# A graph network kernel: the count's Sign loop unrolled, the degrees' inverse roots split, and a later place for two sets of raw rows

### What is the reference?

```python
h = jnp.maximum(_layernorm(x), 0.0)
deg = segment_sum(ones(E), src, N)                     # first layer
dis = where(deg > 0, deg ** -0.5, 0.0)
w = where(src == dst, 0.0, dis[src] * edge_weight * dis[dst])
x = x + segment_sum(w[:, None] * h[dst], src, N) + (dis * dis)[:, None] * h
h = jnp.maximum(_layernorm(x), 0.0)
f = silu(edge_attr_50 @ We1 + be1) @ We2 + be2         # second layer
agg = segment_sum(h[src] * f, dst, N)
x = x + silu(agg @ Wn1 + bn1) @ Wn2 + bn2 + h
```

### What does the change do?

ScalarE's loop over 13 turns of three groups is written out as 39 groups. The inverse roots and what follows from them are worked out for the first 120 columns at the end of the count block, and for the other 271 at the start of VectorE's node block, ahead of its first group; `degrees_set` tells GpSimd and ScalarE. GpSimd asks for 64 raw rows early and 8 behind each batch of coefficients, where it was 67, then 2, then 7; 148 rows come before the edge layer where it was 144, and group 1 of the edge layer fetches none where it fetched 4. ScalarE's `x_norm(2)` moves from behind group 0's sums to behind group 1's.

```diff
--- before.py
+++ after.py
@@ -44,12 +44,13 @@
 X_RUNS = ((3, 0, 2), (8, 2, 2))
 XT = len(X_AT)
 X_TILES = (NG - 1) * XT
-X_EARLY, X_LATE, X_BATCH = 67, 2, 7
-X_MORE = (4, 4)
+X_EARLY, X_BATCH = 64, 8
+X_MORE = (4, 0)
 X_NODES = X_TILES - sum(X_MORE)
 KEPT, REFILLED = 16, 8
 DEEP = KEPT + REFILLED
 ZW = 132
+FIRST_DEGREES = RING * K
 EPS = 1e-5
 MAGIC = float(0x5F3759DF)
 NEWTON = 3
@@ -136,6 +137,16 @@
                     steps.link(e.tensor_scalar(t, t, -0.5, 1.5, ALU.mult, ALU.add))
                     steps.link(e.tensor_tensor(y, y, t, ALU.mult))
 
+        def degrees(cols, some, room):
+
+
+            d, root = d_all[:, cols], r_all[:, cols]
+            nc.vector.tensor_scalar(some, d, 1.0, None, ALU.min)
+            steps.link(nc.vector.tensor_scalar(d, d, 1.0, None, ALU.max))
+            rsqrt(nc.vector, steps, root, d, room)
+            nc.vector.tensor_tensor(s_all[:, cols], d, root, ALU.mult)
+            steps.link(nc.vector.tensor_tensor(dis_all[:, cols], some, root, ALU.mult))
+
         def layernorm_scale(e, steps, n, k, eps_d, st, small, scale):
 
 
@@ -242,10 +253,12 @@
             def pool_program(self, pool):
 
                 pool_steps.eng = pool
-                at, batches = X_EARLY + X_LATE, 2
+                at, batches = X_EARLY, 1
                 for g in range(0, NG, BATCH):
                     many, b = min(BATCH, NG - g), g % RING
                     pool.wait_ge(x_rows_asked, batches)
+                    if g == FIRST_DEGREES // K:
+                        pool.wait_ge(degrees_set, 1)
                     self.coefficients(nc.gpsimd, pool_steps, g, b, b // BATCH, many, K, P, "both" if g else "shift")
                     if g + BATCH < NG:
                         batches += fetch_x_rows(pool, at, X_BATCH)
@@ -268,6 +281,7 @@
         x_rows_stack = ctx.enter_context(ExitStack())
         x_rows = x_rows_stack.enter_context(nc.sbuf_tensor("x_rows", [P, X_TILES, D], F32))
         x_rows_in, x_rows_asked, x_more_in = sem("x_rows_in"), sem("x_rows_asked"), sem("x_more_in")
+        degrees_set = sem("degrees_set")
 
         def x_tile(h, m):
 
@@ -381,7 +395,6 @@
                 fetch_x_rows(pool, 0, X_EARLY)
                 pool.wait_ge(x_rows_asked, 1)
                 nodes_1.coefficients(nc.gpsimd, pool_steps, 0, 0, 0, BATCH, K, P, "scale")
-                fetch_x_rows(pool, X_EARLY, X_LATE)
 
 
             @block.vector
@@ -441,13 +454,9 @@
                 dve.wait_ge(hots_used, NG + 4)
                 steps.link(nc.vector.tensor_copy(q[:, :], sides[:, 0:T + 1]))
                 steps.link(nc.vector.tensor_tensor(q[:, :], q[:, :], sides[:, 1:T + 2], ALU.subtract))
-                steps.link(nc.vector.scalar_tensor_tensor(out=r[:, :], in0=q[:, :], scalar=0.5, in1=deg[:, 0:T + 1],
+                steps.link(nc.vector.scalar_tensor_tensor(out=d_all[:, :], in0=q[:, :], scalar=0.5, in1=deg[:, 0:T + 1],
                                                           op0=ALU.mult, op1=ALU.add))
-                nc.vector.tensor_scalar(t1[:, :], r[:, :], 1.0, None, ALU.min)
-                steps.link(nc.vector.tensor_scalar(d_all[:, :], r[:, :], 1.0, None, ALU.max))
-                rsqrt(nc.vector, steps, r_all[:, :], d_all[:, :], q[:, :])
-                nc.vector.tensor_tensor(s_all[:, :], d_all[:, :], r_all[:, :], ALU.mult)
-                steps.link(nc.vector.tensor_tensor(dis_all[:, :], t1[:, :], r_all[:, :], ALU.mult))
+                degrees(slice(0, FIRST_DEGREES), t1[:, 0:FIRST_DEGREES], q[:, 0:FIRST_DEGREES])
 
             @block.tensor
             def _(pe):
@@ -481,15 +490,14 @@
             def _(act):
 
                 act.wait_ge(edges_set, 1)
-                with act.Fori(0, NG // 3) as i:
-                    for b in range(3):
-                        g = i * 3 + b
-                        act.wait_ge(r_ready, g + 1)
-                        for m in range(ACT_K):
-                            at = K - ACT_K + m
-                            last = nc.scalar.activation(side_r[:, b, m, :], edges_r[:, :], ACT.Sign,
-                                                        scale=-1.0, bias=r_now[:, b, at:at + 1])
-                        last.then_inc(sides_ready, 1)
+                for g in range(NG):
+                    b = g % 3
+                    act.wait_ge(r_ready, g + 1)
+                    for m in range(ACT_K):
+                        at = K - ACT_K + m
+                        last = nc.scalar.activation(side_r[:, b, m, :], edges_r[:, :], ACT.Sign,
+                                                    scale=-1.0, bias=r_now[:, b, at:at + 1])
+                    last.then_inc(sides_ready, 1)
 
 
 
@@ -532,6 +540,9 @@
             def _(dve):
                 for b in range(OUT_RING):
                     nc.vector.memset(zt[:, b, :, D + 1:ZW], 0.0).then_inc(fill_set, 1)
+                many, scratch = T + 1 - FIRST_DEGREES, gt[:, OUT_RING - 1, :, :].rearrange("p k d -> p (k d)")
+                degrees(slice(FIRST_DEGREES, T + 1), scratch[:, 0:many], scratch[:, many:2 * many])
+                dve.sem_inc(degrees_set, 1)
 
                 def group(g, i, b, tiles, n):
                     if to := node_group_ahead(g, i, b, AHEAD):
@@ -554,6 +565,8 @@
             def _(act):
                 def group(g, i, b, tiles, n):
                     slot, cols = b % OUT_RING, bass.ds(g * K, tiles)
+                    if slot == OUT_RING - 1:
+                        act.wait_ge(degrees_set, 1)
                     act.wait_ge(stored[slot], uses(i, b) * 32 + 16)
                     nc.scalar.activation(zt[0:n, slot, 0:tiles, D], d_all[0:n, cols], ACT.Copy)
                     nc.scalar.activation(s_now[0:n, slot, 0:tiles], s_all[0:n, cols], ACT.Copy)
@@ -873,8 +886,10 @@
                             if len(unit) > head:
                                 last = nc.scalar.activation(sums[0:n, b, j + head, 0:D], rest_p[k][0:n, :], ACT.Copy)
                             last.then_inc(sums_ready, 1)
+                        if isinstance(g, int) and g < 2:
+                            x_norm(g + 1, 1 - b)
                         if isinstance(g, int) and g == 0:
-                            x_norm(1, 1)
+                            return
                         if with_x(g + 2):
                             x_norm(g + 2, b)
```

### What does the profiler show before the change?

One profiled execution on the slowest core, in us unless ns is written; L12 is line 12 of the kernel. 1 busy time (PEld: TensorE's weight loads), 2 busy tenths in 40 slices (PEclk: granted clock), 3 DMA queues, 4 the chain that ended last, 5 costly groups with the idle time before them and its releaser, 6 DMA issues. The chain is left out here.

```text
span 2886.5 us, 35365 instructions
## 1 busy us (share of the span) xinstructions
PE 1381.7 (48%) x6912; PEld 1072.9 (37%) x6912; DVE 1769.2 (61%) x7260; ACT 959.3 (33%) x2284; POOL 2290.0 (79%) x2035
## 2 busy tenths in 40 slices
PE   6400134455544555555345544554455445544298
PEld 4300133344433444444333333333333333323298
DVE  8899757667667676676365545554555455545165
ACT  7687501111110111111034433443343334333165
POOL 8677678888888888888768888888888888887597
PEclk9855567766777776667667777777777777777699
DMA  4199745555555555555455555555555555555599
GB/s 159 47 406 414 246 78 99 91 102 99 87 102 99 90 99 89 103 99 87 69 122 121 114 107 104 126 110 106 105 127 108 106 104 127 108 106 107 143 414 394
DMA packets 251632, 398.77 MB, mean 138 GB/s; under 512 B 39004, under 2 KB 174106, under 8 KB 251576
## 3 DMA queue, kind: packets, MB, share of 16 engines
q1 hardware_dynamic: 113976, 294.00, 28.8%
q0 software_dynamic: 137600, 104.17, 28.5%
HBM read 216.81 MB, written 170.72 MB: 134 GB/s over the span
## 5 line engine op out<-in xcount | busy, mean ns | idle before, releaser
L1102 POOL DMA_INDIRECT m_table<-sums,sums_at x391 | 626.3, 1602 | 145.0 <-issue 116.2
L713 POOL DMA_INDIRECT z_table<-sums,sums_at x391 | 633.1, 1619 | 134.0 <-issue 128.3
L907 PE MATMUL head_p<-got,same 128*128 128x128 f32 x2186 | 351.5, 335 | 453.6 <-DMA got<-g_table,gather_at 453.6
L1325 PE MATMUL part_sums<-u_room,message 128*128 128x128 f32 (+4 forms) x782 | 269.9, 495 | 568.8 <-DVE message L1188 568.7
L907 PEld LDWEIGHTS head_p<-got,same 128*128 128x128 f32 x2186 | 345.3, 250 | 478.3 <-DMA got<-g_table,gather_at 285.0
L1081 POOL DMA_INDIRECT u_room<-z_table,gather_at x391 | 386.5, 988 | 120.6 <-issue 115.3
L1325 PEld LDWEIGHTS part_sums<-u_room,message 128*128 128x128 f32 (+1 forms) x782 | 170.1, 231 | 717.2 <-issue 639.9
L921 PE MATMUL dis_p<-dis_all,x_hot 128*128 128x391 f32 x304 | 191.6, 805 | 305.8 <-DVE x_hot L805 305.8
L1236 ACT ACTIVATE u_room<-u_room,coef 128x128 f32<-128x128 f32 x391 | 154.7, 480 | 541.1 <-DVE coef L165 541.1
L690 POOL DMA_INDIRECT got<-g_table,gather_at x239 | 253.9, 1062 | 72.9 <-issue 69.2
L752 DVE SCALAR_TENSOR_TENSOR junk<-spread,key,before 128x128 bf16<-128x128 int32 (+4 forms) x391 | 237.1, 606 | 0.1
(11 more groups left out here) (173 smaller groups left out, 3153.2 us busy)
## 6 DMA issues: line engine op xcount, KB each, us to landing
z_table<-zt SPq DMA_DIRECT2D x39, 660.0 KB, 9.9
zr<-z_table SPq DMA_DIRECT2D x39, 660.0 KB, 7.5
rows_n<-in_x SPq DMA_DIRECT2D x39, 640.0 KB, 11.4
g_table<-gt SPq DMA_DIRECT2D x39, 640.0 KB, 9.9
spread<-in_src_by_tile SPq DMA_DIRECT2D x78, 320.0 KB, 3.8
m_table<-zeros SPq DMA_DIRECT2D x78, 320.0 KB, 4.3
mn<-m_table SPq DMA_DIRECT2D x39, 640.0 KB, 12.0
out<-u_room SPq DMA_DIRECT2D x39, 640.0 KB, 13.2
```

Source lines behind the costliest of these rows:

```text
L713: pool.indirect_dma_start(z_table[:, :], bass.IndirectOffsetOnAxis(sums_at[0:n, b, j:j + 1], axis=0), sums[0:n, b, j, :], None, compute_op ...
L907: last = nc.tensor.matmul(to, same[0:n, b, k, at:at + n], got[0:n, b, unit[later], :], start=(later == m), stop=(later == len(unit) - 1))
L1102: pool.indirect_dma_start(m_table[:, :], bass.IndirectOffsetOnAxis(sums_at[0:n, b, j:j + 1], axis=0), sums[0:n, b, j, :], None, compute_op ...
L1325: last = nc.tensor.matmul(part_sums[:, 0:cols], message[0:n, (b + k) % 2, later, :], same[0:n, b, at:at + cols], start=(later == len(part) ...
```

### How fast was the old version?

| what | value |
|---|---|
| median of 3 runs | 2885.13 us (2880.61 to 2886.77) |
| the profiled execution | 2888.19 us, span 2886.5 us |
| busy share of the span | POOL 79%, DVE 61%, PE 48%, ACT 33% |
| count block, 0 to 134.6 us | from 0 to 100 us: DVE 88.25, ACT 84.59, PE 65.60, POOL 82.52 us busy |
| node block, 134.7 to 335 us | 200 to 300 us: DMA share 1.02, 410 GB/s; DVE 92.31, ACT 81.62, POOL 72.45 us busy |
| start of the first edge layer | 336 to 382 us: POOL 36.86, DVE 33.19, PE 16.79, ACT 3.18 us busy |
| first edge layer, 600 to 800 us | POOL 164.32 us busy in 118 instructions, nearly all indirect issues with 0.30 us between them |

### What was expected?

It took GpSimd to end the count block, DMA to bound the node block and GpSimd to be saturated in the edge layer. Terms +0.5 + 3.5 - 5 = -1 us gave 2884 us, range 2874 to 2891.

### What happened to the run time?

The edit hardly moved the run time (+0.22%).

The changed kernel takes 2889.95 us (median of 13 runs, 2888.58 to 2891.73), the kernel before 2883.86 us (13 runs, 2880.61 to 2886.77): 6.1 us slower, ratio 1.0022, 95% interval 1.0014 to 1.0029. The profiled executions have spans of 2889.3 and 2886.5 us. The profiled execution of before (2888.19 us) lies 4.3 us above the median of its kernel's runs, so the spans of this pair of traces differ by 2.8 of the 6.1 us.

What follows compares the result with a forecast made beforehand.

Steps and rivals of the forecast that it cites:

- the case named for a slower end: GpSimd leaves the count 4 us later still and the edge layer's chain eats its gain: 2893 us; slower given 0.14.
- Table loads: Count block: ScalarE loads its table once instead of 13 times 1.28 us; VectorE sets the pace, its loop ending 9 us sooner.
- GpSimd's rows: Count block: one raw row per 2.2 us while VectorE runs unhindered, some 45 out at 101.6 us, other 19 taking 24 us.
- End of the count block: GpSimd done at about 134.5 us, where VectorE was at 133.8; block ends within 1 us of before, term +0.5 us.
- Roots in two parts: 271 columns moved to the node block cost VectorE some 5.4 us, 2.4 us of it idle before; first z rows 3 us later.
- Node block: Bound by DMA (share 1.02); later first z rows and 9 more raw rows lose 3 to 4 us, term +3.5 us.
- Edge layer: With 4 fetches fewer GpSimd gains 16 us at first; group 2's sums hang on VectorE and TensorE, about 5 us remain.

### Why was the prediction partly right and partly wrong?

The main cause: the count block ends with GpSimd, and a VectorE that no longer waits for ScalarE slows GpSimd down. With ScalarE's loop written out in the kernel before and nothing else changed, VectorE finished the block 7.9 us sooner, the next block began 11.6 us later (146.37 for 134.75 us), and the kernel took 2893.99 us where it had taken 2883.90. With 18 of the 64 early rows of the changed kernel taken off GpSimd (one plain transfer of as many bytes, though of other rows, in their place), its next block began at 121.87 us instead of 139.00 and it took 2874.56 us instead of 2889.95. The other parts of the change win back 4.0 of the 10.1 us that the loop alone costs.

The whole change was forecast at 2884 us, with a range of 2874 to 2891, most likely within 0.2% of before. It took 2889.95 us against 2883.86, which is 0.22% slower: inside the range, but slower clear of the noise (0.14 to 0.29%), where about 1 us of gain was the sum and "slower by over 0.2%" had been given 14%. That it lies inside the range is partly luck: the count block came out 3.75 us and the node block about 3 us worse than their terms, the edge layer about 3 us better. Of the case named for a slower end, GpSimd leaving the count 4 us later came true, and an edge layer without gain did not.

- Table loads: right. 13 loads of 1.28 us became one, and VectorE's loop became the pace at 2.20 us a group. The Trainium skill, "ScalarE activation tables: per-element evaluation and per-set limits", section "Table sets in the compiler and the runtime", says that the back end places table loads per block; the 13 loads of the loop's 13 turns, and the single one without the loop, agree.
- GpSimd's rows: right in mechanism and pace. One row per 2.2 us was forecast until about 101.6 us and one per 1.26 us behind it. The last row was forecast for about 126 us and its issue ended at 125.84; the scales ended at 133.24 us, 1.3 us before the forecast 134.5.
- End of the count block: this step failed, a term of +0.5 us that measured +4.25. "The block ends within 1 us of before" took GpSimd's last scale for the end. The next block began 5.76 us after it, at 139.00 us, 4.25 us later than before. The trace of before had this in it: GpSimd's last row issue ended at 128.76 us, and its next block began at 134.75 us, 5.99 us later. That gap was read as a wait for VectorE, which ended at 133.75 us; the two were nearly balanced. With the loop alone written out the gap was 5.99 us again, with VectorE done 20.58 us before.
- Roots in two parts: right in mechanism and size. The inverse roots of 271 columns, moved into the node block, were forecast to put the first z rows back by about 3 us; it was 3.65 us, and with all roots in the count the first z store came 3.8 us sooner, the count block was no longer, and the time was 3.2 us lower. Shortening VectorE's end of the block buys nothing while GpSimd ends it.
- Node block: under-sized, and its end misread. The block was taken as bound by DMA, with 3 to 4 us allowed for the roots and the nine more raw rows that are fetched there. The roots took 3.65, and 3.0 us more were lost by the start of the edge layer (7.9 us late at the first z store, 10.2 at the last, 10.9 at the edge layer). The nine rows, 64 KB each, are 0.59 MB, which at 410 GB/s is an estimate of 1.4 us. But this block, too, ends with GpSimd: in the four kernels with the nine more rows the edge layer starts 7.3 us behind GpSimd's last row issue, in the kernel before and with the loop alone written out 6.6 us, and the last z store lies 8.5 to 14.6 us ahead of it. The loss goes with the nine rows: with the loop alone written out, which has neither them nor the roots, the block lost nothing (11.6 us late at the first z store, 11.3 at the edge layer); with them but all roots in the count it lost 3.0 us. Its size is less sure: the variant with x_norm(2) put back runs the same node block and lost 6.7 us in it.
- Edge layer: right in mechanism, 5 us forecast, 8.1 us in the trace of the changed kernel. GpSimd stops at group 2 instead of group 1, as forecast, but TensorE's look-up of group 2 begins 53.6 us into the layer instead of 55.9 and its first products of group 2 at 77.2 instead of 82.1 us. In the three variants that kept the fetches out, group 2's first scatter came 83.5 to 84.6 us into the layer, with the loop alone written out, and so with the fetches, 89.9 us, so the gain is between 5.3 and 8.1 us. ScalarE's moved normalization has no part in it that shows: put back, it left the time at 2889.87 us, since in the changed kernel its coefficients were ready at 389.05 us, before the sums of group 1 (389.59).

The sum by the traces is 4.25 + 3.65 + 3.0 - 8.1 = 2.8 us, as the spans differ. The medians differ by 6.1 us. Of the other 3.3 us, 2.8 come from which executions were profiled: that of before is 4.3 us above the median of its kernel, that of after 1.5 us. Where in the kernel these lie is open. From group 2's first scatter on the traces of six nearly equal kernels took 2455.8 to 2460.7 us, and those of before and after are the two longest, so terms of 3 us read from one pair of traces are no surer than that.

### What carries over to other kernels?

When one engine of a joined stage is sped up, look at what its waits had given to another: here VectorE's waits were GpSimd's time to issue. A stage lasts until the first instruction of the next one, not until its engines' last instructions in the trace; where an engine's gap there is much longer than another's, take it as that engine's own until a run with the other engine done early shows otherwise. Look for it at every such boundary: here it stood in front of two stages. Before splitting work across such a boundary, check that its engine ends the stage, since the part moved behind it is paid in full where that engine feeds the transfers.

### What was not expected of the hardware?

- Between GpSimd's last instruction of the count block and its first of the next 5.76 us passed in the changed kernel and in two variants, 5.99 us in the kernel before and with the loop alone written out. With the rows done 6.5 us ahead of the scales it was 4.52 us, and VectorE ended the block. So it is not fixed, and no run shows what it is. From GpSimd's last issue of the node block to the first instruction of the edge layer, on VectorE, 7.31 to 7.32 us passed in the changed kernel and three variants and 6.57 to 6.59 us in the two kernels with the old row counts, though in the changed kernel nothing was busy in the last 5 of them. On VectorE, where it was last, the same step took 0.57 us.
- A table load cost ScalarE's loop 1.28 us and nothing beside it: a turn took 7.58 us, of which 6.26 were the 12 activations (7.54 us with the load). The Trainium skill, "ScalarE: Activation LUTs", section "What ACT_TABLE_LOAD costs", adds a drain of some 1380 ns for a switch to another set; this case reloads the same function and shows no such time.
